# Zeros added to the dequantised weights on VectorE from FFN1's last output block on, in place of LN3's group sums and their matmul term

## The chip, the cores and the metric

The kernel runs on one Trainium2 chip, on its 8 cores at once. Every core has 1024 of the 8192 token rows and all of the weights; the cores exchange nothing. The metric is the device time in microseconds (us) of the slowest core.

## The reference, cut to what matters

```python
def ffn(x):      # used twice, with the same quantised weights
    w = qweight.astype(float32) * scales + scaled_zeros      # [O, 32 groups, 128], one scale and one zero a group
    return x @ w.reshape(O, I).T + bias
def attn(x):     # attn matrix = (w1, w2 product) * sparse_mask
    return gelu(x @ (einsum('ds,td->st', w1, w2) * sparse_mask) + b2)

x = x + 0.5 * ffn(layernorm(x))      # FFN1, behind LN1
x = x + attn(layernorm(x))           # attention-like layer, behind LN2
x = x + 0.5 * ffn(layernorm(x))      # FFN2, behind LN3
```

All matrices are 4096 x 4096. The zeros enter the product in one of two ways: added to the weights element by element, or as one more term of the product. As a zero is the same for the 128 inputs of a group, that term is the sum of x over each group (32 group sums a token) times the 32 zeros of each output.

## The kernel before

**Tiling.** A core's tokens are 8 tiles (j) of 128 rows. The normalised rows are transposed on TensorE into `hT` (128 inputs x 128 tokens a chunk, 32 chunks a tile) and are the stationary operand; the weights stream as 128 x 512 tiles, 512 output columns at a time (8 output blocks, B). A block's weights come in 8 pieces (m) of 128 x 2048 int32, 1 MB each. FFN1 is B = 0 to 7 (m = 0 to 63), FFN2 is B = 8 to 14 (m = 64 to 119, columns 0 to 3583 again) and, for columns 3584 to 4095, the weights of block 7, which stay in the ring and serve both.

**The weight stream.** SyncE loads piece m into `qring`, which has two places (`QR = 2`): load m waits until piece m - 2 is dequantised (`q_load`, L321 to L328). VectorE multiplies it by the scales into the bf16 ring `wring` of 12 places (`dequant`, L805 to L822), and waits for the load (`q_ld`) and for the place (`w_rel`). The count `dq` tells TensorE and SyncE that a piece is done. `s_load` brings a block's scales, `zf_load` its zeros and bias.

**The zeros.** Scales are applied in `dequant`; the zeros are a term of the product. `group_sums` (L554 to L564) makes 32 matmuls of 128 x 128 a tile with a matrix of ones that sums each group; `evict_h` (L881 to L889) puts the sums into `hsT` as a bf16 high and low part; `zterm` (L566 to L571) is one matmul of 98 rows by 512 columns at the end of each tile's product: sums (rows 0 to 95) times zeros, and bias (rows 96 and 97, where `hsT` holds 0.5). `z_high` on ScalarE and `z_low` on VectorE (L824 to L828) make `zrow(B)`. The group sums exist twice, for LN1 and for LN3.

**The stages, and what orders them.** Every engine's program is written out by hand, and waits on counting semaphores.
1. LN1 with the first products of FFN1, then FFN1's blocks 1 to 6 (`slot`, L573), into which `gen` (L604) puts the 32 products that make the attention matrix; its weights `w1`, `w2` come through GpSimd's queue. ScalarE evicts each 128 x 512 product into one of `YS = 5` places and stores it to `y_d` (`y_evict`, L1098 to L1107): product n waits until the store of product n - YS has landed.
2. FFN1's block 7 (`f1`, L623), LN2, attention (`attn`, L641), gelu on ScalarE, the additions on VectorE (`add`, L898), LN3, and block 7's part of FFN2 (`f2`, L664). Tile j's attention is interleaved with `f1` of a later tile and `f2` of an earlier one. The full rows of three tiles are in SBUF at a time: `row_load` (L345 to L357) loads a row of x, `acc_row` on GpSimd adds FFN1's `y_d` to it by DMA, ScalarE squares it (`square_main`, L1120, which waits for that DMA), and when the tile's attention is added `store_row` (L1147) writes it out, after which the next tile's row can be loaded into the place. `row_load(1)` waits for `dq` 64, that is for FFN1's last piece.
3. FFN2's blocks 8 to 14, k = 0 to 6 (`main_piece`, L680): for each piece i, four chunks for each of the 8 tiles, into the 8 PSUM banks. At the end of block k VectorE adds each bank to the residual piece (`evict_main`, L911). VectorE's order (L1054 to L1068) is: pieces 64 to 71; then for each k four dequants of the block after next, the eight evictions of block k, four more dequants, `z_low`. TensorE's first piece of tile j in block k + 1 waits for the eviction of tile j in block k (L686).

## Time and profile before

| | |
|---|---|
| median of 3 runs | 1634.97 us (1520.44 to 1651.47) |
| the profiled execution's own time | 1522.77 us |
| span of its slowest core (5) | 1521.2 us; the eight cores 1503.2 to 1521.2 us |
| TensorE busy | 1294.5 us, 85% of the span |
| VectorE busy | 518.2 us, 34% |
| ScalarE busy | 243.9 us, 16% |
| DMA | 328.45 MB, mean 216 GB/s |
| chain that ended last, by engine | PE 57%, DMA 32%, DVE 4% |

The profile is of one execution on one core. Its times run from the core's first instruction. PE is TensorE, DVE VectorE, ACT ScalarE, POOL GpSimd, SP SyncE; a "q" behind a name is that engine's sequencer, which issues DMAs. Three stretches can be told apart: FFN1 with the attention matrix to some 812 us, the attention stage to 1118 us, and FFN2's seven blocks to 1517 us. The share of busy time means something different in each.

### The profile page before, as it was taken

How to read it: one execution, taken by the hardware profiler on the slowest of the kernel's cores; microseconds unless marked ns; L12 is line 12 of the kernel's file. 1: busy time of each engine (PE TensorE's matmuls, PEld its weight loads, DVE VectorE, ACT ScalarE, POOL GpSimd, SP SyncE). 2: the span in 40 equal slices, each digit the busy share in tenths (PEclk: the TensorE clock that was granted, in tenths of full speed). 3: DMA queues.
4: the chain of work that ended last, by engine and by line, in shares of the span. 5: the costliest groups of instructions: out<-in, count | busy, mean ns of one | idle time of the engine just before them, and what ended most of it. 6: DMA issues, size and time to landing. Idle time of an engine off the chain costs nothing.

```text
span 1521.2 us, 19237 instructions; the slowest of 8 cores (1503.2 to 1521.2 us)
## 1 busy us (share of the span) xinstructions
PE 1294.5 (85%) x7456; PEld 671.9 (44%) x7456; DVE 518.2 (34%) x635; ACT 243.9 (16%) x368; POOL 92.1 (6%) x150
## 2 busy tenths in 40 slices
PE   1678999778697966968997669998999999999998
PEld 1444445344353533534553235554544444444444
DVE  3663412211212122211222244554545444444431
ACT  6541000000000000000001254554400000000000
POOL 2020000000000000000000001000000000000000
PEclk9889999898898988989999769997999999999999
DMA  9989999999999999999989366765278766756731
GB/s 267 302 219 233 279 208 205 224 212 210 218 220 195 226 229 217 223 206 213 240 238 300 79 178 175 215 196 159 118 268 301 259 238 222 269 198 221 264 135 56
DMA packets 71191, 328.45 MB, mean 216 GB/s; under 512 B 8138, under 2 KB 13266, under 8 KB 44480
## 3 DMA queue, kind: packets, MB, share of 16 engines
q0 software_dynamic: 16144, 103.07, 36.9%
q1 hardware_dynamic: 31920, 172.63, 34.9%
q10 hardware_dynamic: 23040, 51.52, 8.9%
q8 instruction: 62, 1.02, 0.3%
q14 instruction: 25, 0.20, 0.1%
HBM read 343.78 MB, written 51.51 MB: 260 GB/s over the span
## 4 chain that ended last, share of the span: by engine, by line
PE 57%; DMA 32%; DVE 4%; issue 3%; ACT 3%; POOL 1%; DVEq 0%; ACTq 0%; SPq 0%; POOLq 0%
DMA w1t<-w 18%; PE psb L700 13%; PE psb L587 10%; PE psg L617 9%; PE ptr L700 6%; PE psg L700 6%; DMA qring<-qw 6%; DMA xrow<-xp 3%; PE psg L674 2%; PE psb L659 2%; PE psb L637 2%; DMA rowq<-y_d 2%; DVE wring L819 2%; DMA rowq<-xn 2%; PE ptr L550 2%
## 5 line engine op out<-in xcount | busy, mean ns | idle before, releaser
L819 DVE TENSOR_TENSOR wring<-qring,s_sb 128x2048 bf16<-128x2048 int32 x120 | 273.8, 2290 | 381.8 <-DMA qring<-qw 361.8
L587 PE MATMUL psb<-wring,hT 128*128 128x512 bf16 x1664 | 363.7, 379 | 4.2 <-DVE wring L819 2.6
L617 PE MATMUL psg<-w2t,w1t 128*128 128x400 bf16 (+4 forms) x1408 | 197.3, 305 | 101.2 <-DMA w1t<-w 101.2
L587 PEld LDWEIGHTS psb<-wring,hT 128*128 128x128 bf16 x1664 | 162.4, 98 | 198.1 <-issue 5.6
L700 PE MATMUL psb<-wring,hT 128*128 128x512 bf16 x896 | 205.9, 379 | 1.7 <-DVE wring L819 1.7
L617 PEld LDWEIGHTS psg<-w2t,w1t 128*128 128x128 bf16 x1408 | 132.0, 104 | 167.1 <-issue 119.8
L550 PE MATMUL ptr<-idg,hrow 128*128 128x128 bf16 x768 | 65.1, 245 | 96.8 <-DVE hT L879 59.7
L1103 ACT ACTIVATE ypc<-psb 128x512 f32<-128x512 f32 x56 | 33.4, 597 | 640.7 <-PE psb L570 624.6
L700 PEld LDWEIGHTS psb<-wring,hT 128*128 128x128 bf16 x896 | 87.5, 98 | 107.8 <-issue 2.1
L925 DVE TENSOR_TENSOR atst<-psg,mkt 128x400 bf16<-128x400 f32 (+1 forms) x32 | 18.1, 564 | 268.4 <-PE psg L617 268.4
L700 PE MATMUL ptr<-wring,hT 128*128 128x512 bf16 x448 | 107.0, 379 | 0.0
L700 PE MATMUL psg<-wring,hT 128*128 128x512 bf16 x448 | 107.0, 379 | 0.0
L550 PEld LDWEIGHTS ptr<-idg,hrow 128*128 128x128 bf16 x768 | 55.2, 110 | 108.4 <-issue 104.5
L700 PEld LDWEIGHTS psg<-wring,hT 128*128 128x128 bf16 x448 | 43.8, 98 | 52.9
L700 PEld LDWEIGHTS ptr<-wring,hT 128*128 128x128 bf16 x448 | 43.8, 98 | 53.0
L659 PE MATMUL psb<-at_sb,hT 128*128 128x262 bf16 (+1 forms) x480 | 62.7, 276 | 0.0
L674 PE MATMUL psg<-wring,hT 128*128 128x512 bf16 x256 | 62.4, 391 | 0.0
L1096 ACT ACTIVATE zb<-zf 98x512 bf16<-98x512 f32 x15 | 9.4, 628 | 312.9 <-DMA zf<-zr 308.6
L915 DVE TENSOR_TENSOR opc<-psb,opc 128x512 f32<-128x512 f32 x28 | 19.4, 692 | 108.5 <-PE psb L570 108.5
L659 PEld LDWEIGHTS psb<-at_sb,hT 128*128 128x128 bf16 x480 | 38.6, 104 | 30.5 <-issue 20.9
L879 DVE COPY hT<-ptr 128x1024 bf16<-128x1024 bf16 x64 | 42.6, 686 | 19.0 <-PE ptr L550 18.9
L637 PE MATMUL psb<-wring,hT 128*128 128x512 bf16 x192 | 47.5, 398 | 0.0
(100 smaller groups left out, 756.9 us busy)
## 6 DMA issues: line engine op xcount, KB each, us to landing
qring<-qw SPq DMA_DIRECT2D x120, 1024.0 KB, 10.7
w2t<-w POOLq DMA_DIRECT2D x32, 1024.0 KB, 21.5
w1t<-w POOLq DMA_DIRECT2D x32, 1024.0 KB, 29.7
y_d<-ypc ACTq DMA_DIRECT2D x56, 256.0 KB, 17.3
opc<-x_d SPq DMA_DIRECT2D x56, 256.0 KB, 9.5
y_out<-opc ACTq DMA_DIRECT2D x56, 256.0 KB, 2.7
xrow<-xp POOLq DMA_DIRECT2D x5, 2048.0 KB, 20.4
mkt<-mask POOLq DMA_DIRECT2D x32, 200.0 KB, 25.2
```

Source lines behind the costliest of these rows:

```text
L550: ins = t.transpose(ptr[n % 2][:, k * 128:(k + 1) * 128], h[:, c * 128:c * 128 + 128], idg[:, 0:128])
L587: ins = t.matmul(psb[gs[k] % 4][:], hTc(j, c), wch(m, c % 4), start=(c == 0), stop=False)
L617: ins = t.matmul(psg[S % 2][:, col:col + n * 16], w1t[:, (S % 2) * 4096 + c * 128:(S % 2) * 4096 + c * 128 + 128], rhs, start=(c == 0 and ...
L637: t.matmul(out, hTc(j, c), wch(m, c % 4), start=(c == 0), stop=False)
L659: ins = t.matmul(psb[n % 2][:, lo - 512 * b:hi - 512 * b], hTc(j, S), at_sb[:, o:o + hi - lo], start=False, stop=(k == len(parts) - 1))
L674: ins = t.matmul(out, hTc(j, c), wch(56 + c // 4, c % 4), start=(c == 0), stop=False)
L700: ins = t.matmul(out, hTc(j, c), wch(m, cc), start=(c == 0), stop=False)
L819: v.tensor_tensor(wring[:, w0:w0 + 2048].rearrange("p (c o) -> p c o", o=512), qring[:, q0:q0 + 2048].rearrange("p (c o) -> p c o", o=512) ...
L879: v.tensor_copy(hT[:, o:o + 1024], ptr[n % 2][:]).then_inc(ev_d, 1)
L915: v.tensor_tensor(opiece(n), f2_bank(j), opiece(n), op=ALU.add).then_inc(dv_f2, 1)
L925: v.tensor_tensor(atst[:, o + a:o + z], psg[S % 2][:, a:z], mkt[:, o + a:o + z], op=ALU.mult).then_inc(dv_gen, 1)
L1103: s.activation(ypiece(n), psb[n % 4][:], AF.Copy, accum_out=sums2[:, 10 * j + ob:10 * j + ob + 1]).then_inc(ac_ev, 1)
```

## The change

- `dequant` stays as it was for B < 7. From B = 7 on (m = 56 to 119, 64 pieces) it is two instructions: the product of the int32 weights with the scales is written as f32 over the same place of `qring`, then, behind a wait for it, the zeros of the block are added and the sum is written to `wring` as bf16. The count `dq`, which frees the place of `qring` and tells TensorE, comes with the second.
- The zeros are loaded by `z_load(B)` as 128 x 512 f32 (256 KB a block) into two new tiles: `z_sb0`, where the fifth place for y was (`YS` is 4), and `z_sb1`, in the place of `hrow2`, free once tile 7's LN2 rows are transposed. `z_load(7)` stands ahead of SyncE's loads of block 7, `z_load(8)` ahead of `q_load(64)`, the others behind their block's `s_load`.
- `group_sums` and `evict_h` are gone for LN3 (8 of each), and the order of batches in the `ptr` banks is without them. LN1's stay.
- For B >= 7 the last matmul of each product is `bias`: rows 96 and 97 alone, with no wait for the sums. `zterm` stays for B < 7.

```diff
-YS = 5
+YS = 4
...
+            def z_load(B):
+                if B == 8:
+                    sync.wait_ge(pe_gen, 32)
+                    sync.wait_ge(pe_tr, BN[2, 7, 3] + 1)
+                elif B > 8:
+                    sync.wait_ge(dq, 8 * (B - 1))
+                k = (B + 1) % 2
+                sync.dma_start(out=z_sb[k][:], in_=zs[B % 8]).then_inc(z_ld[k], 16)
...
+            def bias(out, j, B):
+
+                t.wait_ge(dv_z, B + 1)
+                return t.matmul(out, hsT[96:KZ, j * 128:(j + 1) * 128], zrow(B)[96:KZ, :],
+                                start=False, stop=True)
...
-                    if b == 5:
-                        group_sums(3, j - 1)
...
-            group_sums(3, 6)
             for q in range(4):
                 f2(6, q)
             transposes(3, 7)
             for q in range(3):
                 f2(7, q)
-            group_sums(3, 7)
             f2(7, 3)
...
-                v.tensor_tensor(wring[:, w0:w0 + 2048].rearrange("p (c o) -> p c o", o=512),
-                                qring[:, q0:q0 + 2048].rearrange("p (c o) -> p c o", o=512),
-                                s.unsqueeze(1).to_broadcast([128, 4, 512]),
-                                op=ALU.mult).then_inc(dq, 1)
+                if B < 7:
+                    v.tensor_tensor(w3, q3, s.unsqueeze(1).to_broadcast([128, 4, 512]),
+                                    op=ALU.mult).then_inc(dq, 1)
+                else:
+                    k = (B + 1) % 2
+                    if m % 8 == 0:
+                        v.wait_ge(z_ld[k], 16 * ((B - 7) // 2 + 1))
+                    f3 = qring[:, q0:q0 + 2048].bitcast(F32).rearrange("p (c o) -> p c o", o=512)
+                    chain(v.tensor_tensor(f3, q3, s.unsqueeze(1).to_broadcast([128, 4, 512]),
+                                          op=ALU.mult))
+                    v.tensor_tensor(w3, f3, z_sb[k][:].unsqueeze(1).to_broadcast([128, 4, 512]),
+                                    op=ALU.add).then_inc(dq, 1)
...
-                evict_h(3, j - 1)
...
             evict_t(3, 7, 0)
             evict_t(3, 7, 2)
-            evict_h(3, 7)
             dequant(64)
```

On VectorE at the end of FFN1, from piece 59 to the first eviction of block 7; before:

```order
L819 TENSOR_TENSOR wring<-qring,s_sb 128x2048 [waits q_ld1,w_rel]
L827 TENSOR_TENSOR zb<-zf,zb 33x512 [waits ac_z]
L819 TENSOR_TENSOR wring<-qring,s_sb 128x2048 [waits q_ld0,w_rel]
L819 TENSOR_TENSOR wring<-qring,s_sb 128x2048 [waits q_ld1,w_rel]
L819 TENSOR_TENSOR wring<-qring,s_sb 128x2048 [waits q_ld0,w_rel]
L819 TENSOR_TENSOR wring<-qring,s_sb 128x2048 [waits q_ld1,w_rel]
L895 SCALAR_TENSOR_TENSOR rowd,sums_53<-psg,rowd 128x512 [waits row_ld0,pe_f1]
```

and now:

```order
L842 TENSOR_TENSOR qring<-qring,s_sb 128x2048 [waits q_ld1,w_rel]
L844 TENSOR_TENSOR wring<-qring,z_sb_77 128x2048 [waits ve]
L850 TENSOR_TENSOR zb<-zf,zb 33x512 [waits ac_z]
L842 TENSOR_TENSOR qring<-qring,s_sb 128x2048 [waits q_ld0,w_rel]
L844 TENSOR_TENSOR wring<-qring,z_sb_77 128x2048 [waits ve]
L842 TENSOR_TENSOR qring<-qring,s_sb 128x2048 [waits q_ld1,w_rel]
L844 TENSOR_TENSOR wring<-qring,z_sb_77 128x2048 [waits ve]
L842 TENSOR_TENSOR qring<-qring,s_sb 128x2048 [waits q_ld0,w_rel]
L844 TENSOR_TENSOR wring<-qring,z_sb_77 128x2048 [waits ve]
L842 TENSOR_TENSOR qring<-qring,s_sb 128x2048 [waits q_ld1,w_rel]
L844 TENSOR_TENSOR wring<-qring,z_sb_77 128x2048 [waits ve]
L918 SCALAR_TENSOR_TENSOR rowd,sums_53<-psg,rowd 128x512 [waits row_ld0,pe_f1]
```

Each of the pieces 59 to 63 takes two instructions, the second waiting for the first (`ve`), and only the second counts `dq`.

On TensorE at the end of the attention stage, from tile 7's part of block 7 (`f2(7)`) to the first matmul of FFN2's block 8; before:

```order
L674 MATMUL psg<-wring,hT 128x512 [waits dv_f2,ev_d]
L674 MATMUL psg<-wring,hT 128x512 x7
L674 MATMUL psg<-wring,hT 128x512 [waits ev_a]
L674 MATMUL psg<-wring,hT 128x512 x7
L674 MATMUL psg<-wring,hT 128x512 [waits ev_d]
L674 MATMUL psg<-wring,hT 128x512 x7
L562 MATMUL ptr<-hT,idg 128x128 [waits ev_d,ev_a]
L562 MATMUL ptr<-hT,idg 128x128 x31
L674 MATMUL psg<-wring,hT 128x512 [waits ev_a]
L674 MATMUL psg<-wring,hT 128x512 x7
L570 MATMUL psg<-zb,hsT 128x512 [waits ev_d,dv_z]
L700 MATMUL psb<-wring,hT 128x512 [waits dv_at,dq]
```

and now:

```order
L692 MATMUL psg<-wring,hT 128x512 [waits dv_f2,ev_d]
L692 MATMUL psg<-wring,hT 128x512 x7
L692 MATMUL psg<-wring,hT 128x512 [waits ev_a]
L692 MATMUL psg<-wring,hT 128x512 x7
L692 MATMUL psg<-wring,hT 128x512 [waits ev_d]
L692 MATMUL psg<-wring,hT 128x512 x7
L692 MATMUL psg<-wring,hT 128x512 [waits ev_a]
L692 MATMUL psg<-wring,hT 128x512 x7
L588 MATMUL psg<-zb,hsT 128x512 [waits dv_z]
L718 MATMUL psb<-wring,hT 128x512 [waits dv_at,dq]
```

The 32 matmuls of the group sums of tile 7 are gone, and with them the wait of the last matmul for their eviction (`ev_d`).

On VectorE at the same place, from the eviction of tile 6's product to piece 66; before:

```order
L909 TENSOR_TENSOR ypc<-psg,ypc 128x512 [waits y7_ld2,pe_f2]
L879 COPY hT<-ptr 128x1024 [waits pe_tr] x2
L887 CAST hsT<-ptr 96x128 [waits pe_tr]
L888 TENSOR_TENSOR hsT<-ptr,hsT 32x128 [waits ve]
L819 TENSOR_TENSOR wring<-qring,s_sb 128x2048 [waits q_ld0,s_ld0,w_rel,st_x22]
L819 TENSOR_TENSOR wring<-qring,s_sb 128x2048 [waits q_ld1,w_rel]
L909 TENSOR_TENSOR ypc<-psg,ypc 128x512 [waits y7_ld3,pe_f2]
L819 TENSOR_TENSOR wring<-qring,s_sb 128x2048 [waits q_ld0,w_rel]
```

and now:

```order
L932 TENSOR_TENSOR ypc<-psg,ypc 128x512 [waits y7_ld2,pe_f2]
L902 COPY hT<-ptr 128x1024 [waits pe_tr] x2
L842 TENSOR_TENSOR qring<-qring,s_sb 128x2048 [waits q_ld0,s_ld0,w_rel,st_x22,z_ld1]
L844 TENSOR_TENSOR wring<-qring,z_sb_78 128x2048 [waits ve]
L842 TENSOR_TENSOR qring<-qring,s_sb 128x2048 [waits q_ld1,w_rel]
L844 TENSOR_TENSOR wring<-qring,z_sb_78 128x2048 [waits ve]
L932 TENSOR_TENSOR ypc<-psg,ypc 128x512 [waits y7_ld3,pe_f2]
L842 TENSOR_TENSOR qring<-qring,s_sb 128x2048 [waits q_ld0,w_rel]
L844 TENSOR_TENSOR wring<-qring,z_sb_78 128x2048 [waits ve]
```

The eviction of the sums is gone, piece 64 follows the transposes' evictions at once, and it waits for the zeros too (`z_ld1`).

## Rows read from the trace of the kernel before

**Rows 1.** The page's first line
```profile
span 1521.2 us, 19237 instructions; the slowest of 8 cores (1503.2 to 1521.2 us)
```
**Rows 2.** Busy time by stretch: PE, PEld, DVE, ACT, POOL, TensorE clock, DMA share, GB/s
```profile
200.00:760.00 560.00, 457.84 (x2588) 246.94 (x2587) 107.57 (x73) 28.64 (x80) 48.55 (x91) 0.91 1.01 216
...
852.00:1118.00 266.00, 232.09 (x1719) 131.10 (x1716) 124.95 (x296) 125.28 (x183) 16.22 (x19) 0.89 0.54 163
1118.00:1517.00 399.00, 398.88 (x1848) 180.56 (x1848) 167.79 (x117) 3.78 (x6) 0.00 (x0) 1.00 0.63 221
```
**Rows 3.** The chain that ended last, FFN1's end: start, length, what
```profile
793.26 2.30 DVE wring L819
...
795.62 14.47 DMA qring<-qw
...
810.26 2.30 DVE wring L819
...
812.62 15.85 DMA rowq<-xn
...
829.06 15.88 DMA rowq<-y_d
```
**Rows 4.** The chain that ended last, a row stored in the attention stage
```profile
1008.39 12.32 DMA x_d<-rowq
```
**Rows 5.** ScalarE, timeline, the squares of tiles 6 and 7
```profile
1018.54 3.19 ACT L1126 ACTIVATE hrow<-rowd 128x3584 bf16<-128x3584 f32 x1
...
1052.34 3.19 ACT L1126 ACTIVATE hrow<-rowq 128x3584 bf16<-128x3584 f32 x1 [3.31 <-DMA rowq<-y_d]
```
**Rows 6.** TensorE, timeline of the attention stage: start, length, line, tiles, [idle before]
```profile
1028.79 1.95 PE L562 MATMUL ptr<-hT,idg 128*128 128x128 bf16 x32
...
1033.69 0.37 PE L649 MATMUL psb<-b_bf,ones_bf 1*128 1x512 bf16 x1 [1.83 <-DVE roww L902]
...
1095.72 1.95 PE L562 MATMUL ptr<-hT,idg 128*128 128x128 bf16 x32
...
1118.12 3.61 PE L700 MATMUL psb<-wring,hT 128*128 128x512 bf16 x16 [1.65 <-DVE wring L819]
```
**Rows 7.** SyncE, timeline: the loads of pieces 64 and 65 issued
```profile
1105.51 0.81 SPq L327 DMA_DIRECT2D qring<-qw  x2
```
**Rows 8.** VectorE, timeline from LN3 of tile 7 into FFN2
```profile
1101.22 2.41 DVE L872 TENSOR_SCALAR hrow<-rowq,st 128x4096 bf16<-128x4096 f32 x1 [0.87 <-POOL st L463]
...
1114.63 0.29 DVE L887 CAST hsT<-ptr 96x128 bf16<-96x128 f32 x1 [6.90 <-PE ptr L562]
1115.02 0.28 DVE L888 TENSOR_TENSOR hsT<-ptr,hsT 32x128 bf16<-32x128 f32 x1
1115.69 4.49 DVE L819 TENSOR_TENSOR wring<-qring,s_sb 128x2048 bf16<-128x2048 int32 x2 [0.38 <-PE psg L674]
...
1164.91 2.29 DVE L819 TENSOR_TENSOR wring<-qring,s_sb 128x2048 bf16<-128x2048 int32 x1 [1.57 <-DMA qring<-qw]
1167.82 0.69 DVE L915 TENSOR_TENSOR opc<-psb,opc 128x512 f32<-128x512 f32 x1 [0.61 <-PE psb L570]
1168.90 0.69 DVE L915 TENSOR_TENSOR opc<-psb,opc 128x512 f32<-128x512 f32 x1 [0.39 <-PE psb L570]
...
1265.75 2.29 DVE L819 TENSOR_TENSOR wring<-qring,s_sb 128x2048 bf16<-128x2048 int32 x1 [1.25 <-DMA qring<-qw]
1281.85 0.69 DVE L915 TENSOR_TENSOR opc<-psb,opc 128x512 f32<-128x512 f32 x1 [13.80 <-PE psb L570]
```
**Rows 9.** Groups by line, all of the span: busy, mean ns of one
```profile
L819 DVE TENSOR_TENSOR wring<-qring,s_sb 128x2048 bf16<-128x2048 int32 x120 | 273.8, 2290 | 381.8 <-DMA qring<-qw 361.8
...
L649 PE MATMUL psb<-b_bf,ones_bf 1*128 1x512 bf16 x64 | 26.8, 419 | 10.3 <-DVE rowq L902 8.0 <-DVE roww L902 1.8 <-DVE rowd L902 0.5
```
**Rows 10.** Issue line L327, the weight pieces
```profile
DMA to landing us min/median/max: 4.7/10.7/34.7
```
**Rows 11.** Issue line L1106, the stores of y
```profile
DMA to landing us min/median/max: 4.0/17.3/36.4
```

More of the change, by code:

```diff
@@ L60, in _batches @@
     tr(2, 2)
-    hs(3, 0)
     for j in range(2, 7):
         tr(3, j - 1)
-        hs(3, j - 1)
         tr(2, j + 1)
     tr(3, 6)
-    hs(3, 6)
     tr(3, 7)
-    hs(3, 7)
     return out
@@ L169, in build_nc @@
     scal = nc.dram_tensor("scal", [8, 128, 512], F32, kind="ExternalInput").ap()
+    zs = nc.dram_tensor("zs", [8, 128, 512], F32, kind="ExternalInput").ap()
     zr = nc.dram_tensor("zr", [8, KZ, 512], F32, kind="ExternalInput").ap()
@@ L192, in build_nc @@
     zf_ld = sem1("zf_ld")
+    z_ld = semn("z_ld", 2)
     q_ld = semn("q_ld", QR)
@@ L277, in build_nc @@
     junk = at("junk", 1024, BF16, 2, dyn + 58368)
+    z_sb = [at("z_sb0", 512, F32, 4, dyn + 71360), at("z_sb1", 512, F32, 4, dyn + 46080)]
     opc = at("opc", FR * 512, F32, 4, dyn)
@@ L392, in _ @@
                 zf_load(B)
+                if B == 7:
+                    z_load(7)
                 for i in range(8):
@@ L405, in _ @@
             y7_load(6)
+            z_load(8)
             q_load(64)
@@ L417, in _ @@
                 s_load(B)
+                z_load(B)
                 zf_load(B)
@@ L564, in group_sums, with zterm @@
                 ins.then_inc(pe_tr, 1)
-            def zterm(out, l, j, B):
-                batch_ready(l, j, 4)
+            def zterm(out, j, B):
+                batch_ready(1, j, 4)
                 t.wait_ge(dv_z, B + 1)
                 return t.matmul(out, hsT[0:KZ, j * 128:(j + 1) * 128], zrow(B),
+                                start=False, stop=True)
+            def bias(out, j, B):
+                t.wait_ge(dv_z, B + 1)
+                return t.matmul(out, hsT[96:KZ, j * 128:(j + 1) * 128], zrow(B)[96:KZ, :],
                                 start=False, stop=True)
@@ L592, in slot @@
                     for k, j in enumerate(js):
-                        zterm(psb[gs[k] % 4][:], 1, j, ob).then_inc(pe_f1, 1)
+                        zterm(psb[gs[k] % 4][:], j, ob).then_inc(pe_f1, 1)
             def early(js, m):
@@ L638, in f1 @@
                 if q == 3:
-                    zterm(out, 1, j, 7).then_inc(pe_f1, 1)
+                    bias(out, j, 7).then_inc(pe_f1, 1)
             def attn(j, b):
@@ L677, in f2 @@
                 if q == 3:
-                    zterm(out, 3, j, 7).then_inc(pe_f2, 1)
+                    bias(out, j, 7).then_inc(pe_f2, 1)
             def main_piece(k, i, j):
@@ L703, in main_piece @@
                 if i == 7:
-                    zterm(out, 3, j, 8 + k).then_inc(pe_f2, 1)
+                    bias(out, j, 8 + k).then_inc(pe_f2, 1)
             t.wait_ge(cst_ld, 16 * 5)
@@ L734, in _ @@
             for j in range(4):
-                zterm(psb[j][:], 1, j, 0).then_inc(pe_f1, 1)
+                zterm(psb[j][:], j, 0).then_inc(pe_f1, 1)
             for p in range(2, 4):
@@ L761, in _ @@
             transposes(2, 2)
-            group_sums(3, 0)
             for j in range(2, 7):
@@ L818, in dequant @@
                 s = s_sb[:, (B % 2) * 512:(B % 2) * 512 + 512]
-                v.tensor_tensor(wring[:, w0:w0 + 2048].rearrange("p (c o) -> p c o", o=512),
-                                qring[:, q0:q0 + 2048].rearrange("p (c o) -> p c o", o=512),
-                                s.unsqueeze(1).to_broadcast([128, 4, 512]),
-                                op=ALU.mult).then_inc(dq, 1)
+                q3 = qring[:, q0:q0 + 2048].rearrange("p (c o) -> p c o", o=512)
+                w3 = wring[:, w0:w0 + 2048].rearrange("p (c o) -> p c o", o=512)
+                if B < 7:
[10 more added lines that the diff above has]
+                                    op=ALU.add).then_inc(dq, 1)
             def z_low(B):
@@ L1014, in _ @@
             evict_t(2, 2, 2)
-            evict_h(3, 0)
             front(3, 1)
@@ L1046, in _ @@
                 add(7, b)
-            evict_h(3, 6)
             front(3, 7)
@@ L1253, in lay_out @@
     zt = zer.reshape(8, 512, 32).transpose(0, 2, 1)
+    zsl = np.repeat(zt, 4, axis=1)
     fl = fb.reshape(8, 1, 512)
@@ L1259, in lay_out @@
              "w1": w1l, "w2": w2l, "mask": ml, "b2": b2.reshape(8, 512), "qw": ql, "scal": sl,
-             "zr": zl, "ident": ident} for c in range(8)]
+             "zs": zsl, "zr": zl, "ident": ident} for c in range(8)]
 def kernel(L0_attn_x, L0_attn_w1, L0_attn_w2, L0_attn_b2, L0_attn_sparse_mask,
```

## The prediction, made before the changed kernel was run

> **What bounds the kernel now.** I read the page's first line and the busy time by stretch first, then the chain that ended last, then the timelines of the engines where the change touches them. The slowest core's span is 1521.2 us [rows 1]; its own time is 1522.77 us, so 1.6 us lie around the span. My sum is made against 1522.77. The three runs shown have a median of 1634.97, but their lowest, 1520.44, is within 0.2% of the profiled one; I forecast a time beside the profiled one. Three stretches have three limits [rows 2]. In FFN1 (200 to 760 us) the DMA share is 1.01 at 216 GB/s: transfers bound it. In the attention stage (852 to 1118) TensorE is busy 232 of 266 us, DMA 0.54, VectorE 125: TensorE leads, with waits. In FFN2's seven blocks (1118 to 1517) TensorE is busy 398.9 of 399.0 us, 57.0 a block, and VectorE 167.8: nothing there costs until VectorE is late by more than its slack. Between the first two the chain runs through the last weight pieces: dequant 61 at 793.26, piece 63's load 14.47, dequant 63 at 810.26, then at 812.62 the load of row 1, which waits for `dq` 64, 15.85, and the addition of y to it, 15.88 [rows 3].
>
> **The price of a second instruction.** A dequant is 2.29 us for 2048 elements (mean of 120) [rows 9]. The trace has no f32 plus f32 of this size. Below, LN3's scaling does 4096 f32 elements with per-row scalars in 2.41 us [rows 8], 1.2 us for 2048; above, the dequant's own 2.29, a two-tensor instruction with the same broadcast operand. I take 2.29, the nearest in form. The handover by a semaphore between two dependent instructions is 0.10 us (1114.63 + 0.29 to 1115.02) [rows 8]. So each piece from 56 on costs 2.39 us more, 4.68 in all; 64 pieces, 153 us of VectorE, which is idle most of the time. What counts is which of them lie on a path.
>
> The row of 2.41 us shows that f32 can go at twice the rate. The Trainium skill (VectorE: DVE Perf Modes, "The perf-mode tier table") says that a two-tensor instruction on f32 stays at one element a cycle, as its second read port is taken, and only one-tensor ones double. By that rule the added instruction is 2.29, by LN3's rate 1.2; the sum below would be some 6 us lower by the latter. The rule makes that rival unlikely.
>
> **The change, part by part.**
>
> *FFN1's end.* Row 1's load waits for the second instruction of piece 63. On the path dequant 61, load 63, dequant 63 [rows 3] there are two pieces more to add, 4.8; piece 61's own load waits for piece 59, a third, 7.2, if every flight is as long as before. The flights there (14.47) are long as DMA is full, and a load issued later finds others ended, so the lower end may even be undercut: say 2.4 to 7.2. I take 5.5. All behind it hangs on row 1's load, and moves with it: +5.5. TensorE's own wait for piece 63 grows, but it ends before that row is there.
>
> *More transfers.* One z load of 0.26 MB falls into the stretch where DMA is full: at 216 GB/s [rows 2] 1.2 us if all of it is paid, 0 if not. I take +1. The seven others are loaded where the DMA share is 0.54 or 0.63: 0.
>
> *The group sums.* One is 1.95 us on TensorE (1028.79) [rows 6], eight in all, 15.6 at most. Tiles 0 to 3 stand where TensorE goes on without a wait to speak of: 4 x 1.95 = 7.8 saved. For tile 4 TensorE waits 1.83 us behind it, for VectorE (1033.69) [rows 6], and VectorE there is behind ScalarE, whose square of tile 6 started as the row's transfers ended (1018.54); tile 7's waited 3.31 us for them (1052.34) [rows 5]. Row 7's way from the store of row 4 (1008.39) [rows 4] to that square is 43.95 us of transfers: it moves up with the store, but no faster, so what goes at tiles 4 and 5 becomes a wait: 0. I count -7.8 up to here; between -4 (the rows' transfers set the pace sooner) and -11.7 (tiles 4 and 5 count too). Dropping `evict_h`, two instructions of 0.29 and 0.28 [rows 8], gives VectorE time that it does not lack.
>
> *Into FFN2.* Taking out tile 6's sums (1095.72) [rows 6] lets `f2(6)` start 1.95 earlier, but then the transposes wait for LN3 of tile 7, ready at 1101.22 + 2.41 = 1103.6 [rows 8]. Loads 64 and 65 are issued at 1105.51 [rows 7]; with some 5 us of flight, the shortest being 4.7 [rows 10], piece 64 is there by 1110.7. Before, its dequant waited to 1115.69 behind the sums of tile 7 (VectorE idle 6.90) [rows 8], and TensorE started FFN2 at 1118.12 after 1.65 idle [rows 6]. Now dequant 64 runs from 1110.8 to 1115.5, behind the load; TensorE, through `f2(7)` without the sums, is there at 1114 or so. FFN2 starts at 1115.5 instead of 1118.12: -2.6, between -0.5 (a load of 7 us) and -4.
>
> *FFN2's first block.* VectorE must do pieces 64 to 75 before it evicts block 8. Before, it did so from 1115.69 to 1164.91 + 2.29 = 1167.2, just in time for the eviction at 1167.82 (idle 0.61) [rows 8]. With two places the path is 64, 65, then 67, 69, 71, 73, 75, each behind its load, which waits for the piece before it in its place: 7 x 2.39 = 16.7 more. It starts 4.9 earlier (1110.8), so it ends at 1167.2 - 4.9 + 16.7 = 1179.0. TensorE needs tile 0's bank at 1115.5 + 57.0 = 1172.5, the eviction takes 0.69, so VectorE must be there by 1171.8: a stall of 7.2 at equal flights. The five flights were (51.5 - 7 x 2.29) / 5 = 7.1 each; a place was in flight 7.1 of 9.4 us, now 7.1 of 11.8, so they overlap less, and a lone one can be 4.7 [rows 10]. I take 0.7 off each: stall 3.7; ends 0 and 7.2.
>
> *The other blocks.* After the evictions VectorE does pieces 4 to 7 of a block, `z_low`, which SyncE's zeros load waits for, and 0 to 3 of the next. Of the eight, the first, 6, 7, 0, 1 and 3 lie on the path, the others are beside a load: 6 x 2.39 = 14.3. Before, VectorE waited 13.80 us for TensorE at the block's end (1265.75 + 2.29 to 1281.85) [rows 8]. It is late by 0.5 of an eviction that may be 6.5 late: seven tiles more at the pitch of 1.08 (1167.82 to 1168.90) [rows 8], less 0.39 and 0.69, pass before TensorE wants the first bank again. Evictions done late go back to back, 0.7 instead of 1.08, which gives 2 to 3 us back a block. 0; if every load is a little longer, up to +12 over six blocks.
>
> *The rest, at nothing.* The bias matmul of two rows streams the same 512 columns as that of 98; attention's bias of one row, as wide, takes 419 ns in the mean [rows 9], no more and no less than its neighbours: 0. Four places for y: product n waits for the store of n - 4, two pairs of tiles back, at least 2 x 66 matmuls x 0.216 us (399.0 / 1848) [rows 2] = 28.5 us. A store lands in 17.3, at most 36.4 [rows 11]; the worst is 8 us late for ScalarE, and TensorE needs that bank only a pair (14.3 us) later. 0; if that cover were gone, a few us once.
>
> **The sum.** 1522.8 + 5.5 + 1 - 7.8 - 2.6 + 3.7 + 0 = 1522.6 us, 0.0% from before. Own range 1512 to 1533.
>
> **The rivals.**
> 1. *VectorE's loop becomes the bound of FFN2: slower.* It decides once the loop from one block's evictions to the next is over 57.0 us. For it: 14.3 against 13.8 of wait, only two places for pieces, a load more a block. Against: DMA share 0.63, the 6.5 us of grace, the back-to-back evictions. With each of about four flights a block 1 us longer the loop is near 59, six blocks cost 6 x 2, plus the first block's 7.2 and FFN1's 7.2: 1540. With 2 us each, 1553 and more.
> 2. *Shorter flights give all back.* A load issued later finds free engines: FFN1's end +2.4, no stall in the first block: 1522.8 + 2.4 + 1 - 7.8 - 2.6 = 1515.8. For it: 4.7 against a median of 10.7 [rows 10]. Against: the flights of 7.1 at a share of 0.63.
> 3. *The rows' transfers set the attention stage, and the sums' removal gives little.* -3 in place of -7.8: 1527.4. For it: square 6 started on its transfer's end, square 7 waited 3.31 [rows 5]. Against: up to tile 5 there is no such wait.
> 4. *The added instruction goes at LN3's rate:* each 1.3 instead of 2.39; FFN1's end +3, dequant 64 ends 1.1 sooner (-3.7), no stall: 1522.8 + 3 + 1 - 7.8 - 3.7 = 1515.3.
>
> **How the numbers follow.** Forecast 0.48, rival 1 0.20 (0.06 of it beyond 1553), rival 2 0.15, rival 3 0.14, rival 4 0.03. The predicted time is 1522.6. The range 1511 to 1542 holds rivals 2, 3 and 4 and the near part of rival 1, and leaves out its far part and gains larger than I can build. A measurement of this kernel tells about 2%, 30 us, from no change. Faster by over 2% (below 1492) would take twice all the group sums: 0.02. Slower by over 2% (above 1553) is rival 1's far part and what I have not seen: 0.07. Within: 0.91.
>
> **What would show it.** In the profile after: two instructions a piece near 2.3 us each; row 1's load issued some 5 us later after dequant 59 than before; attention stage shorter by 8 to 10 us, with a longer wait at the square of tile 7 or before; TensorE's first matmul of FFN2 behind dequant 64; one wait of 0 to 7 us for an eviction at the start of block 9, and none later. It is wrong if TensorE waits at several block starts, if piece 63's path grows by over 8 us, if the attention stage keeps its length, or if the added instruction is near 1.2 us.

## The result, and the profile after

The changed kernel takes 1525.39 us (median of 7 runs), the kernel before 1520.44 in the same rounds. The ratio is **1.0042, 95% interval 1.0028 to 1.0056**: slower by 0.4%, some 6 us, where the forecast was no change at 1522.6. The size is within the 2% that I called the bound, but the interval excludes no change.

The slowest core's span, answering [rows 1], and its busy time by stretch, answering [rows 2] (the columns are those of that group):

```profile
span 1522.8 us, 18733 instructions; the slowest of 8 cores (1509.8 to 1522.8 us)
...
841.00:1098.00 257.00, 213.57 (x1462) 114.01 (x1463) 119.70 (x285) 130.43 (x189) 18.49 (x20) 0.89 0.57 169
1098.00:1515.00 417.00, 410.02 (x1842) 175.60 (x1840) 293.43 (x171) 3.78 (x6) 0.00 (x0) 1.00 0.63 218
```

The last row is the one to read (its stretch starts 6 us ahead of FFN2 and ends 4 us ahead of FFN2's end): there are about as many matmuls as before, at a clock of 1.00 again, yet TensorE is busy 410 us there, not 399. A wait would show as less busy time, not as more. One core's span moves by several us between executions, so I compare stages, each from one event to the next, as means over the 8 cores, worked out from the timelines:

| us | before | after | after - before | forecast |
|---|---|---|---|---|
| start to the last gen matmul | 771.4 | 770.8 | -0.6 | |
| to the square of tile 1 (FFN1's end) | 67.8 | 68.6 | +0.8 | +6.5 |
| to the end of LN3 of tile 7 (attention) | 255.0 | 248.0 | -7.0 | -7.8 |
| to FFN2's first matmul | 14.5 | 12.4 | -2.1 | -2.6 |
| FFN2: first matmul to TensorE's last | 399.3 | 414.3 | +15.0 | +3.7 |

In some executions the cores of one die show a lower granted clock and take longer; the medians count these, the ratios leave them out, and from the profiles of e7 and e13, below, which are of this kind, only the cores of the other die are read (0 to 3 and 4 to 7).

The measured differences add up to +6.1. Two terms are near what they measured, one is 5.7 too high and one 11.3 too low. They stand in different stages and partly cancel: that the total came as near as 6 us is luck.

The second instruction costs what the working took, 2.29 us; this is the table of groups, as in [rows 9], with the bias matmuls into `psb` under it:

```profile
L844 DVE TENSOR_TENSOR wring<-qring,z_sb 128x2048 bf16<-128x2048 f32 x64 | 146.7, 2292 | 6.7
L842 DVE TENSOR_TENSOR qring<-qring,s_sb 128x2048 f32<-128x2048 int32 x64 | 146.4, 2288 | 117.3 <-DMA qring<-qw 108.7 <-PE psb L605 8.1
...
L588 PE MATMUL psb<-zb,hsT 2*128 2x512 bf16 x34 | 13.1, 384 | 0.0
```

So the rule that I weighed (the Trainium skill, VectorE: DVE Perf Modes, "The perf-mode tier table") agrees with the trace: an f32 plus f32 instruction goes at the rate of the int32 one. The last row is the trap: the two-row matmul has a length of 384 ns, as any other. A modelled end hides its price; the distance to the next start shows it. TensorE with its weight loads (PEld), the same place in FFN2, first before (core 5):

```profile
1281.14 0.10 PEld L570 LDWEIGHTS psb<-zb,hsT 98*128 98x128 bf16 x1
1281.36 0.38 PE L570 MATMUL psb<-zb,hsT 98*128 98x512 bf16 x1
1281.36 0.75 PEld L700 LDWEIGHTS psb<-wring,hT 128*128 128x128 bf16 x4
1281.58 1.03 PE L700 MATMUL psb<-wring,hT 128*128 128x512 bf16 x4
...
1282.44 0.38 PE L570 MATMUL psb<-zb,hsT 98*128 98x512 bf16 x1
```

and after (core 6):

```profile
1276.35 0.09 PEld L588 LDWEIGHTS psb<-zb,hsT 2*128 2x128 bf16 x1 [0.42 <-issue]
1276.36 0.38 PE L588 MATMUL psb<-zb,hsT 2*128 2x512 bf16 x1
1276.67 0.55 PEld L718 LDWEIGHTS psb<-wring,hT 128*128 128x128 bf16 x4 [0.23 <-issue]
1276.67 1.04 PE L718 MATMUL psb<-wring,hT 128*128 128x512 bf16 x4
...
1277.64 0.38 PE L588 MATMUL psb<-zb,hsT 2*128 2x512 bf16 x1
```

Before, the load of 98 rows starts one matmul ahead (1281.14, its matmul at 1281.36), and the next load starts with that matmul. After, the load of two rows starts only with its own matmul (1276.35 and 1276.36), and the next load waits until 1276.67, when it should be a matmul ahead too. A product's five matmuls take 1.28 us instead of 1.08. From one start to the next, it is 215 ns into the matmul of 98 rows and 220 out of it, and 312 and 317 with two rows (medians over some 50 of them in FFN2): 0.194 us more each, and FFN2 has 7 blocks x 8 tiles = 56. That makes 10.9 us.

The Trainium skill (TensorE: Matmul & The Clock Gate, "Step-by-step: what each phase is for") says that the time of a weight load follows its columns, "row count K doesn't matter here". For the load itself the trace agrees (0.09 us for 2 rows, 0.10 for 98). For the matmuls around the load the row count does matter here, by 0.194 us.

The chain at FFN1's end, answering [rows 3]:

```profile
793.40 2.29 DVE qring L842
...
795.78 2.30 DVE wring L844
...
798.15 13.45 DMA qring<-qw
...
811.76 2.30 DVE qring L842
...
814.16 2.30 DVE wring L844
...
816.52 10.87 DMA rowq<-xn
...
827.97 15.23 DMA rowq<-y_d
```

Each piece has two instructions, as forecast, but row 1's load (`rowq<-xn`) takes 10.87 us instead of 15.85. And at block 9's start is the stall that the working expected, VectorE first, then TensorE:

```profile
1161.58 2.29 DVE L842 TENSOR_TENSOR qring<-qring,s_sb 128x2048 f32<-128x2048 int32 x1 [1.87 <-DMA qring<-qw]
1163.98 2.29 DVE L844 TENSOR_TENSOR wring<-qring,z_sb 128x2048 bf16<-128x2048 f32 x1
1166.19 2.48 DVE L938 TENSOR_TENSOR opc<-psb,opc 128x512 f32<-128x512 f32 x4
```

```profile
1164.15 0.38 PE L588 MATMUL ptr<-zb,hsT 2*128 2x512 bf16 x1
1167.13 3.18 PE L718 MATMUL psb<-wring,hT 128*128 128x512 bf16 x14 [2.59 <-DVE opc L938]
```

It is 2.59 us here, 2.3 in the mean with a small wait at the first pieces. No other block start has one: rival 1 did not come.

### The profile page after: what moved, and what is told of

The parts are those of the page before. It is cut to its first block, busy times and chain, and to the rows that moved or that the text cites. A ratio compares the mean times of both kernels' runs of the same rounds, so it can differ in the third digit from the quotient of the medians.

```text
span 1522.8 us, 18733 instructions; the slowest of 8 cores (1509.8 to 1522.8 us)
## 1 busy us (share of the span) xinstructions
PE 1286.5 (84%) x7200; PEld 647.4 (43%) x7200; DVE 656.7 (43%) x683; ACT 243.7 (16%) x368; POOL 93.9 (6%) x150
## 4 chain that ended last, share of the span: by engine, by line
PE 54%; DMA 32%; DVE 5%; issue 4%; ACT 3%; POOL 1%; SPq 0%; DVEq 0%; ACTq 0%; POOLq 0%
DMA w1t<-w 20%; PE psb L718 11%; PE psb L605 11%; PE psg L635 9%; DMA qring<-qw 6%; PE ptr L718 6%; PE psg L718 6%; DMA xrow<-xp 4%; PE psb L677 3%; PE psb L655 2%; PE psg L692 2%; PE ptr L562 2%; DVE qring L842 1%; DVE wring L844 1%; PE psb L667 1%
## 5 line engine op out<-in xcount | busy, mean ns | idle before, releaser
L605 PE MATMUL psb<-wring,hT 128*128 128x512 bf16 x1664 | 365.1, 380 | 5.1 <-DVE wring L835 3.5
L635 PE MATMUL psg<-w2t,w1t 128*128 128x400 bf16 (+4 forms) x1408 | 193.7, 302 | 103.0 <-DMA w1t<-w 102.8
L835 DVE TENSOR_TENSOR wring<-qring,s_sb 128x2048 bf16<-128x2048 int32 x56 | 127.6, 2288 | 214.3 <-DMA qring<-qw 208.8
L718 PE MATMUL psb<-wring,hT 128*128 128x512 bf16 x896 | 207.8, 381 | 7.0 <-DVE wring L844 4.4
L842 DVE TENSOR_TENSOR qring<-qring,s_sb 128x2048 f32<-128x2048 int32 x64 | 146.4, 2288 | 117.3 <-DMA qring<-qw 108.7
L844 DVE TENSOR_TENSOR wring<-qring,z_sb 128x2048 bf16<-128x2048 f32 x64 | 146.7, 2292 | 6.7
```

Source lines behind the costliest of these rows:

```text
L605: ins = t.matmul(psb[gs[k] % 4][:], hTc(j, c), wch(m, c % 4), start=(c == 0), stop=False)
L635: ins = t.matmul(psg[S % 2][:, col:col + n * 16], w1t[:, (S % 2) * 4096 + c * 128:(S % 2) * 4096 + c * 128 + 128], rhs, start=(c == 0 and ...
L718: ins = t.matmul(out, hTc(j, c), wch(m, cc), start=(c == 0), stop=False)
L835: v.tensor_tensor(w3, q3, s.unsqueeze(1).to_broadcast([128, 4, 512]), op=ALU.mult).then_inc(dq, 1)
L842: chain(v.tensor_tensor(f3, q3, s.unsqueeze(1).to_broadcast([128, 4, 512]), op=ALU.mult))
L844: v.tensor_tensor(w3, f3, z_sb[k][:].unsqueeze(1).to_broadcast([128, 4, 512]), op=ALU.add).then_inc(dq, 1)
```

## The experiments

Times and ratios are against the kernel before in the same rounds. "Attention" is from the square of tile 1 to FFN2's first matmul (269.5 before, 260.3 after), "FFN1's end" from the last gen matmul to that square, both as means over the 8 cores; "wait" is TensorE's in FFN2.

**e1: the zeros' rows back to 98, with zeros in them.** The matmul has 98 rows, of which 0 to 95 are multiplied by zero, so the group sums stay out.

```diff
-                return t.matmul(out, hsT[96:KZ, j * 128:(j + 1) * 128], zrow(B)[96:KZ, :],
+                return t.matmul(out, hsT[0:KZ, j * 128:(j + 1) * 128], zrow(B),
```

> The changed kernel with one difference: the last matmul of each product from block 7 on has all 98 rows again, and the zeros' rows of its moving operand are loaded as 0, so that the result is the same. Theory A (the two-row matmul does not overlap with its neighbours, 0.2 us each, 72 of them): FFN2 takes 402 to 403 us from TensorE's first matmul of block 8 instead of 414.3, the attention stage 2 to 3 us less than 260.3, the ratio to the kernel before is 0.993 to 0.997. Theory B (VectorE's second instruction slows TensorE in FFN2, by late evictions or by a shared memory): FFN2 stays at 412 to 415 us and the ratio at 1.003 to 1.005.

FFN2 405.2 us (414.3 after), distances 215 and 220 as before, wait 3.8 (2.3 after), attention 260.9; ratio 0.9989 [0.9967, 1.0011]. The change's loss is gone. The distances and FFN2's length bear out theory A and not B, but the gain is smaller than A had it (FFN2 402 to 403, attention 2 to 3 us less, ratio up to 0.997): the wait grew, and attention did not shrink.

**e2: the other way round, the kernel before with two rows from block 7 on.** It leaves out the zeros' part of these blocks.

```diff
-                return t.matmul(out, hsT[0:KZ, j * 128:(j + 1) * 128], zrow(B),
+                r = 0 if B < 7 else 96
+                return t.matmul(out, hsT[r:KZ, j * 128:(j + 1) * 128], zrow(B)[r:KZ, :],
```

> The kernel before with one difference: the last matmul of each product from block 7 on has rows 96 and 97 alone (it leaves the zeros out of FFN1's block 7 and of FFN2). Group sums, the single instruction of the dequant and five places for y stay. Theory A: FFN2 takes 399.3 + 56 x 0.2 = 410.5 us, the attention stage up to 3 us more, the ratio is 1.007 to 1.010. Theory B: 399.3 us and 1.000.

FFN2 410.5 us on every core against 399.3: +11.2 for 56 matmuls, 0.20 each; distances 312 and 317. Attention 268.7, so the 16 two-row matmuls of that stage cost nothing that shows. Ratio 1.0079 [1.0048, 1.0111]. With e1 this settles the largest miss from both sides.

**e3: e1 without the additions** (one instruction a piece throughout; the zeros of these blocks are left out).

```diff
-                if B < 7:
+                if B < 15:
```

> The 98-row kernel without the second instruction: the dequant is the single one of before in all blocks (it leaves the zeros out of block 7 and FFN2); no group sums, loads of the zeros kept. Against the 98-row kernel it gives the price of 64 second instructions. If they cost what the trace after shows (about 1 us at FFN1's end, 2.3 us of waits in FFN2's first block): 3 to 5 us less than the 98-row kernel, FFN2 399.3 us, ratio 0.990 to 0.993. If FFN1's end costs the 5.5 us of the prediction: 7 to 9 us less. If VectorE's instructions slow TensorE throughout: FFN2 falls by over 5 us against the 98-row kernel.

FFN2 399.3, no wait, attention 258.8, ratio 0.9942 [0.9918, 0.9966]. This is what the group sums are worth alone; the additions cost the rest up to e1: 5.9 us in FFN2 and 2.1 in attention, of which 1.5 on the way into FFN2. The medians of the two are 8.7 us apart, which by the expectation's numbers would speak for 5.5 us at FFN1's end; the stages do not: FFN1's end is 67.7 here and 67.2 in e1.

**e4: the kernel before with four places for y.**

```diff
-YS = 5
+YS = 4
```

> The kernel before with YS = 4 in place of 5 and nothing else. As predicted, stores land before the place is wanted or TensorE's bank covers it: ratio 1.000, within 0.001. If the places bound ScalarE in FFN1 (stores of up to 36 us): 1.002 or more.

FFN2 399.3, attention 268.7, ratio 0.9994 [0.9969, 1.0019]: nothing that shows, as forecast.

**e5 to e8: which rows, how many.** The changed kernel with other rows in the bias matmul (which changes what is computed: e5 to e7 leave the bias out and add products of group sums, e8 keeps the bias and adds such products; the work is otherwise the same).

```diff
-                return t.matmul(out, hsT[96:KZ, j * 128:(j + 1) * 128], zrow(B)[96:KZ, :],
+                return t.matmul(out, hsT[0:2, j * 128:(j + 1) * 128], zrow(B)[0:2, :],
```

> The changed kernel with the last matmul of block 7 and on at rows 0 and 1 in place of 96 and 97 (it leaves the bias out and adds a product of two group sums). Read: FFN2's length from TensorE's first matmul of block 8, and the pitch of the matmuls around the last one, 0.31 us each with rows 96 and 97, 0.22 with 98 rows. If the place in the array (row 96) is the cause: 403 us, 0.22. If it is that a part of the rows is used: 412 to 415 us, 0.31.

> The same with 64 rows, 0 to 63 (it leaves the bias out and adds group sums times zeros). If only a very short operand is slow: 0.22 and 403 us. If every operand that takes half of the rows or less is slow: 0.31 and 412 to 415 us.

> The same with 66 rows, 0 to 65 (it leaves the bias out and adds group sums times zeros). If the cause is the step between half and more than half of the rows: 0.22 us and 401 to 406 us, unlike 64 rows, though only two rows more. If the cost grows as rows go: between the 64 rows and the 98 rows.

> The same with 34 rows, 64 to 97, the upper half (it leaves the bias in and adds group sums times the zeros' low part). By the half rule: 0.31 us and 412 to 415 us. By a rule of two rows only: 0.22 us.

| rows | distance in / out, ns | FFN2, us |
|---|---|---|
| 0 to 97 (e1) | 215 / 220 | 405.2 |
| 0 to 65 (e7, cores 0 to 3) | 215 / 220 | 403.8 |
| 0 to 63 (e6) | 312 / 319 | 414.8 |
| 64 to 97 (e8) | 312 / 319 | 414.8 |
| 0 and 1 (e5) | 312 / 318 | 415.7 |
| 96 and 97 (after) | 312 / 317 | 414.3 |

Where the rows lie does not matter, nor how few they are: 64 cost as much as 2. 66 rows cost as little as 98. TensorE in e7, core 0:

```profile
1258.00 0.38 PE L588 MATMUL psb<-zb,hsT 66*128 66x512 bf16 x1
1258.22 1.03 PE L718 MATMUL psb<-wring,hT 128*128 128x512 bf16 x4
1259.08 0.38 PE L588 MATMUL psb<-zb,hsT 66*128 66x512 bf16 x1
```

The product takes 1.08 us, as with 98 rows before.

**e9: the same cure for attention's bias.** If a matmul of two rows costs 0.19 us, those of one row in the attention stage do too, also in the kernel before. Their 64 are made 128 rows with a one-hot operand (an identity column, broadcast), the other rows of `b2_bf` being zero.

```diff
-                t.matmul(psb[n % 2][:], ones_bf[q:q + 1, :],
-                         b2_bf[q:q + 1, (b // 4) * 512:(b // 4) * 512 + 512],
+                t.matmul(psb[n % 2][:], idg[:, q:q + 1].to_broadcast([128, 128]),
+                         b2_bf[:, (b // 4) * 512:(b // 4) * 512 + 512],
```

> The kernel before with attention's 64 one-row bias matmuls made over 128 rows: the stationary operand is one column of the identity repeated, b2's other rows are set to 0, the result is the same. If these matmuls pay the 0.2 us that the two-row one pays, TensorE loses 64 x 0.2 = 12.8 us in the attention stage; as rows' transfers and VectorE set a part of it, 5 to 11 us come back: stage 258 to 264 us instead of 269, ratio 0.993 to 0.997. If they are hidden by waits: 268 to 270 us and 1.000.

The distances fall from 311 / 317 to 216 / 216. TensorE in the attention stage, before (core 5):

```profile
1005.60 0.38 PE L649 MATMUL psb<-b_bf,ones_bf 1*128 1x512 bf16 x1
1005.91 0.81 PE L659 MATMUL psb<-at_sb,hT 128*128 128x6 bf16 x6
```

and with 128 rows (core 6):

```profile
1008.85 0.38 PE L651 MATMUL psb<-b_bf,idg 128*128 128x512 bf16 x1
1009.06 0.80 PE L661 MATMUL psb<-at_sb,hT 128*128 128x6 bf16 x6
```

The next start comes after 0.21 us, not 0.31, and the lengths tell nothing of it. Attention is 262.7 us, -6.8 of the 64 x 0.196 = 12.5 us that TensorE is spared; ratio 0.9967 [0.9935, 0.9999].

**e10: in FFN2's first block only, evictions after two dequants instead of four** (on e1).

```diff
+                n = 2 if k == 0 else 4
                 if k < 6:
-                    for i in range(4):
+                    for i in range(n):
                         dequant(8 * (9 + k) + i)
```

> The 98-row kernel with VectorE's evictions of block 8 moved two pieces ahead (after piece 73 instead of 75). Nothing is left out. If FFN2's 5.9 us over 399.3 are VectorE's lateness in the first block alone: FFN2 399.3 to 400 us, no wait at the start of block 9 nor later, ratio to the kernel before 0.993 to 0.997. If the loop as such is over 57 us, waits appear at later blocks, FFN2 403 us or more.

The wait at block 9's start is gone, and one of 2.4 to 9.0 us stands at block 10's, since ten dequants now lie between these two. FFN2 405.8, ratio 1.0002 [0.9975, 1.0029]. The wait moved, which is the second of the two outcomes.

**e12: e10 with e9's edit.**

> 98 rows, early evictions of block 8, and attention's bias over 128 rows, together. FFN2 399.3 to 400 us, the attention stage 5 to 9 us below the 98-row kernel's 260.9 where the last experiments add up, ratio to the kernel before 0.985 to 0.992; if the rows' transfers take over in the attention stage, 0.990 to 0.995.

Attention 257.2 (260.0 in e10), FFN2 407.3, ratio 0.9970 [0.9936, 1.0005], outside both ranges. With the sums gone the bias cure gives 2.8 us, not 6.8. What takes its place, the rows' transfers or another wait, was not tried.

**e13: the load of the attention matrices behind row 1's addition** (on e1), as row 1's load had become shorter for a reason I did not know.

```diff
+            acc_row(1)
             g.wait_ge(pe_gen, 32)
...
-            acc_row(1)
```

> The 98-row kernel with GpSimd's load of the attention matrix moved behind the addition to row 1 (nothing left out). It tests why FFN1's end did not grow: if row 1's transfers wait for bandwidth there, not for their issue, then without the matrix's load beside them they are several us shorter: from dequant 63 to the square of tile 1 21 us or less instead of 25.7. If they have a fixed length: 25 to 26 us. Whether the whole gets faster depends on the matrix being there for the first attention product; ratio 0.995 to 1.005.

The means of cores 4 to 7, against the same cores of e1: row 1's load takes 9.7 us (10.3), so its length there is not held by that load, and from dequant 63 to the square it is 25.3 us, the second outcome. But FFN1's last dequantisation is 39.4 us after the last gen matmul (41.5), and FFN1's end 64.7 (67.4). Ratio 0.9943 [0.9916, 0.9971], just below the expected range.

**e14: evictions after two dequants in every block** (on e1), so that eight lie between any two.

```diff
-                    for i in range(4):
+                    for i in range(2):
```

> Edit: the kernel with zeros of 98 rows; in FFN2's loop on VectorE 2 dequants, not 4, stand ahead of each block's evictions, in every block, so that 8 dequants stand between any two rows of evictions. Theory (the wait at a block's start is the time of the dequants that VectorE has yet to do when the first block's last group ends, and it goes if no loop is longer than 8 dequants and the first eviction comes early): TensorE waits 0 to 0.5 us in FFN2 on every core, FFN2 takes 399.3 to 400.5 us in the mean (405.2 with 4 ahead, 405.8 with 2 ahead in the first block alone), the ratio to the kernel before is 0.993 to 0.997. Rival (VectorE has too little slack for the second instruction at all: the wait only moves to another block, as it did from block 9's start to block 10's): waits of 2 us or more in the mean, FFN2 403 or more, ratio 0.998 to 1.002.

Five cores wait under 1 us in all (FFN2 400.1 to 401.3), but cores 4, 5 and 6 wait 9.8, 8.6 and 3.1. FFN2 is 404.3 in the mean, ratio 0.9982 [0.9962, 1.0002]. VectorE and TensorE on core 4:

```profile
1318.50 2.29 DVE L842 TENSOR_TENSOR qring<-qring,s_sb 128x2048 f32<-128x2048 int32 x1 [6.89 <-DMA qring<-qw]
...
1320.89 2.29 DVE L844 TENSOR_TENSOR wring<-qring,z_sb 128x2048 bf16<-128x2048 f32 x1
...
1325.49 2.29 DVE L844 TENSOR_TENSOR wring<-qring,z_sb 128x2048 bf16<-128x2048 f32 x1
1327.70 2.48 DVE L938 TENSOR_TENSOR opc<-psb,opc 128x512 f32<-128x512 f32 x4
...
1328.64 5.28 PE L718 MATMUL psb<-wring,hT 128*128 128x512 bf16 x12 [4.30 <-DVE opc L938]
```

VectorE idles 6.89 us for a piece that landed late, then does two pieces back to back and is late for the evictions by 4.30. So the rival's outcome (the mean wait is 2.8 us), and its reason with one more link: on this core, with two instructions a piece and two places for packed pieces, one long flight is enough. Rival 1 of the prediction exists, on some cores, once the evictions are moved earlier.

**e16: e14 with e9's and e13's edits.**

> Edit: the kernel of 2 dequants ahead in every block, with attention's bias matmuls of 128 rows and the load of the attention matrices put behind row 1's addition. Theory (the gains stand in different stages and add up): against the same kernel without these two edits the attention stage is 2 to 4 us shorter and the way from the last gen matmul to the first square of FFN1's last rows 3 to 5 us shorter; ratio to the kernel before 0.986 to 0.992. Rival (both gains end in the wait for the rows' transfers, which took over when the group sums left): the attention stage stays within 1 us of 260 and the ratio is 0.993 to 0.996.

Attention 257.6 (260.0 in e14), FFN1's end 63.0 (66.8), FFN2 402.6; ratio 0.9937 [0.9911, 0.9962]. Both stages gained what the theory said, but FFN2 keeps a loss of 3.3, and the ratio misses the range; it lies in the rival's, though not for the rival's reason, as attention did shrink.

**e17: the kernel before with e9's and e13's edits.**

> Edit: the kernel before (one instruction a piece, zeros of 98 rows, group sums) with attention's bias matmuls of 128 rows and the load of the attention matrices put behind row 1's addition. The disputed point is why FFN1's end cost nothing, although the last piece's dequantisation came 5 us later. Theory (row 1's load runs beside the load of the attention matrices in the kernel before, 15.9 us; issued 5 us later it runs mostly behind it, 10.9 us): with that load out of the way row 1's load takes 10 to 12 us here too, and from the last gen matmul to the first square of FFN1's last rows it is 62 to 65 us (67.8 before); the ratio is 0.990 to 0.995, with the attention stage at 262.7 as with the bias matmuls alone. Rival (the load is shorter for another cause, the weights' queue): row 1's load stays at 14 to 16 us, that way at 66 to 68 us, and the ratio at 0.996 to 0.999, as with the bias matmuls alone.

FFN1's end is 59.4 us (67.8 before), better than either said; row 1's load takes 9.9 us (14.1 before, means of 8 cores). Of the 8.4 us, 3.9 are ahead of row 1's load: the last dequantisation comes 33.6 us after the last gen matmul (37.5 before). e17 ran on another chip than e3, but e1 and e14, which are alike up to there and ran one on each, have an FFN1's end of 67.2 and 66.8, so the chip does not explain it. The chain on the slowest core, 3, answering [rows 3]:

```profile
786.98 11.60 DMA qring<-qw
...
798.74 2.30 DVE wring L821
...
801.11 10.66 DMA rowq<-xn
```

14.47 and 15.85 us have become 11.60 and 10.66. Attention is 263.6, FFN2 399.3, with no wait. **1496.62 us against 1514.47, ratio 0.9895 [0.9867, 0.9924]**: faster than the kernel before, by just more than the theory's range, and so than the changed one.

**e11: the second instruction in FFN1's last block alone** (on e1; FFN2's pieces have one instruction, and their zeros are left out).

```diff
-                if B < 7:
+                if B != 7:
```

> Edit: zeros of 98 rows, the second instruction in the 8 pieces of FFN1's last block alone, one instruction in all of FFN2's. Theory (the 8 added instructions are given back by row 1's load, which then no longer runs beside the load of the attention matrices): from the last gen matmul to the last dequantisation of FFN1 41 to 43 us (37.7 without additions), but to the first square of FFN1's last rows 67 to 69, FFN2 399.3 us with no wait, the whole 1504 to 1508 in the profile, as without any addition. Rival (as the prediction had it, the delay passes through): 71 to 73 us to that square.

The last dequantisation comes 40.7 us after the last gen matmul (37.7 in e3), the square 66.0, FFN2 399.3 with no wait. Row 1's load takes 10.1 us, where it takes 13.8 in e3. The eight additions alone do it, and cost nothing. The kernel took 1500.99 us in its one run. It, the dequantisation and the square came earlier than the theory's ranges; the rival's 71 to 73 is far off.

## Why the prediction was wrong, step by step

- **The price of a second instruction** was right: 2.29 us, bound by the form, not by LN3's rate. Rival 4 fell. (The working puts its price at some 6 us in one place and at 7.3, the right sum, in the other.)
- **"The rest, at nothing" failed, and this is the miss that made the forecast wrong.** It said that the bias matmul of two rows streams the same 512 columns and that attention's of one row takes 419 ns like its neighbours. Both are true of the length in the profile, and neither is the price. The mean of a matmul's length is not its share of the engine; I should have read the start of the next one. The trace of before shows it: the next start comes 0.22 us after a matmul of 98 rows and 0.31 after one of one row. The term measured +11.2 in FFN2 (e2).
- **FFN1's end** was +5.5 and measured about 0 (with the zeros' load +0.8 in the place of +6.5). The step's first half held: the last dequantisation came 42.5 us after the last gen matmul instead of 37.5, +5.0. The second half, "all behind it hangs on row 1's load, and moves with it", failed: that load went from 14.1 to 9.6 us (means of 8 cores). In the kernel before it runs beside the transfer of the attention matrices, whose landing on the slowest core of each kernel is, before and after:

```profile
DMA to landing us min/median/max: 43.3/43.3/43.3
```

```profile
DMA to landing us min/median/max: 28.4/28.4/28.4
```

  In the mean it lands at 824.0 before, just past row 1's load (809.0 to 823.0), and at 815.7 after, 2.3 us into it (813.4 to 823.0). e3 and e11 show that the eight additions make the difference (41.1 against 30.2 us for that transfer, on two chips; e1, on e3's chip, has 29.2), e17 that without it beside, the load takes 9.9 us with no addition at all. Why the additions let the matrices' transfer end sooner is argued, not shown: the pieces' loads start further apart and leave it room. It was rival 2's mechanism at this one place, and I gave rival 2's first-block half with it, which did not come.
- **The group sums** were -7.8 and measured -7.0 up to the end of LN3 of tile 7; e3 without additions has the same (-7.1). Rival 3 had -3. Counted from the square of tile 1, the first attention matmul of tile 4 comes 6.1 us earlier than before, that of tile 6 5.5 and that of tile 7 6.8 (means of 8 cores): the gain is made in the early tiles and the later sums give next to nothing, as the step had it. The longer wait at the square of tile 7 did not come (ScalarE's idle time before it is 2.1 us before, 1.0 after); where the later sums' time went is open.
- **Into FFN2** was -2.6 and measured -2.1: dequant 64 started 7.5 us after LN3 of tile 7 instead of 12.1, and its second instruction gives part of it back (e3: 10.9 us to the first matmul, after: 12.4).
- **FFN2's first block** was a stall of 3.7. It measured 2.3 in the changed kernel, which reaches the evictions later as its matmuls are slower, and 3.8 in e1, where they are not. FFN2 there is 405.2 = 399.3 + 3.8 + 2.1, and nearly all of the 2.1 is the granted clock. Before, it is 1.00 on every core throughout FFN2. In e1 it is 0.50, the lower level of 1.2 GHz, for 3.4 or 6.8 us at a time on cores 0, 1, 3, 5 and 7: on 0, 1 and 5 at FFN2's start, and on 0, 1, 3 and 7 around the end of the wait for block 8's evictions. Matmuls take twice as long in them, which makes some 0.9 and 1.0 us in the mean. Core 1, a wait of 5.65 us from 1154.85 on (columns as in [rows 2]; 10 matmuls take 4.09 us at 0.50, 117 take 25.00 at 1.00):

```profile
1120.00:1150.00 30.00, 30.00 (x141) 13.58 (x140) 23.91 (x12) 0.63 (x1) 0.00 (x0) 1.00 0.59 199
1155.00:1175.00 20.00, 14.49 (x58) 6.15 (x59) 17.07 (x14) 0.00 (x0) 0.00 (x0) 0.83 0.96 326
1157.80:1164.60 6.80, 4.09 (x10) 1.46 (x11) 6.64 (x9) 0.00 (x0) 0.00 (x0) 0.50 0.99 291
1175.00:1200.00 25.00, 25.00 (x117) 11.34 (x116) 16.39 (x9) 0.63 (x1) 0.00 (x0) 1.00 0.52 174
```

  TensorE was at 2.4 GHz, stood still, was granted 1.2 GHz from within the wait until 4.1 us after it, and 2.4 again. I had not priced that. Not every wait brings it: cores 4 and 6 waited 2.45 and 3.33 us and stayed at 1.00.
- **The other blocks** were 0, and the changed kernel has no wait there. How thin that was shows in e10 and e14.
- **Four places for y** were 0 and are (e4).

The sum with measured terms: 0.8 - 7.0 - 2.1 + 11.2 + 2.3 and 1.5 for the rest of FFN2 is 6.7 (1.4 of this 1.5 is the clock, 0.50 for 3.4 or 6.8 us at FFN2's start or after the wait on six of the eight cores). Less 0.6 before the last gen matmul, it is 6.1.

## What to carry to other kernels

Price a small matmul by the distance from its start to the next start, not by its length, and do not let an operand shrink to half the array's rows or fewer between matmuls of 128 rows: zeros in the spare rows were cheaper here, and 66 rows were enough. A delay behind which a transfer waits may be paid by the transfer that runs beside it, so look at what shares the DMA engines with the load on the path, and move that out of its way first. Before work is given to an idle engine, look at which instruction of it is awaited at the stage's seams and how many flights its ring of buffers holds; idle time in the sum says little about either.

## What was not expected of the hardware

- A matmul whose operands have 64 rows or fewer, between matmuls of 128 rows, costs 0.19 to 0.20 us more than one of 66, 98 or 128, at 2.4 GHz, wherever its rows lie (312 / 317 to 319 ns against 215 / 220, and 311 / 317 against 216 / 216 for attention's). The trace shows that its weight load and the next are not pulled ahead. The Trainium skill (TensorE: Matmul & The Clock Gate, "The mechanism") says that a load is pulled ahead where its row group does not conflict with the running matmul's, or where it goes to the background buffer. By row groups alone the 98 rows should wait as the 2 do, and they don't; what in the array sets the bound between 64 and 66 rows these runs leave open.
- The load of one row of 2 MB took 9.9 us in the mean without the transfer of the attention matrices beside it (e17), and 14.1 beside it (before).
- The granted clock fell to 0.50 for 6.8 us in and after a wait of TensorE of 5.65 us (e1, core 1), while waits of 2.45 and 3.33 us on cores 4 and 6 left it at 1.00.
